# Two products with one adjacency matrix: v turned on VectorE, wide sums held in PSUM, narrow rounds among the wide ones, e centered at the start

**Trace summary.** One profiled execution on the slowest core, in us unless ns is written; L12 is line 12 of the kernel. 1 busy time (PEld: TensorE's weight loads), 2 busy tenths in 40 slices (PEclk: granted clock), 3 DMA queues, 4 the chain that ended last, 5 costly groups with the idle time before them and its releaser, 6 DMA issues.

```text
span 389.7 us, 12437 instructions
## 1 busy us (share of the span) xinstructions
PE 373.7 (96%) x5826; PEld 221.8 (57%) x5826; DVE 289.6 (74%) x339; ACT 60.0 (15%) x157; POOL 39.6 (10%) x50
## 2 busy tenths in 40 slices
PE   4997999999999999999999999999999999999992
PEld 4663456645654664466456536644664574467982
DVE  6999359965982989398569829883985799298546
ACT  5511300400040013004000400220040004002221
POOL 4746600000000000000000000000000000000055
PEclk9999999999999999999999999999999999999999
DMA  8999999995993899299759939992996699200012
GB/s 273 390 386 382 387 385 385 384 386 200 388 386 143 295 387 384 68 394 386 255 193 387 385 119 333 386 359 84 391 387 226 224 387 385 89 2 2 5 57 81
DMA packets 55603, 108.39 MB, mean 278 GB/s; under 512 B 2528, under 2 KB 3552, under 8 KB 55552
## 3 DMA queue, kind: packets, MB, share of 16 engines
q1 hardware_dynamic: 54976, 107.49, 75.6%
q10 hardware_dynamic: 448, 0.05, 0.1%
q0 software_dynamic: 128, 0.07, 0.1%
HBM read 106.29 MB, written 1.31 MB: 276 GB/s over the span
## 4 chain that ended last, share of the span: by engine, by line
PE 88%; SPq 6%; DMA 3%; DVE 1%; ACT 1%; issue 0%
PE v_sum L571 41%; PE h_sum L600 32%; PE h_sum L627 8%; SPq L194 5%; DMA work<-adj_dram 3%; PE h_sum L614 2%; PE v_sum L614 2%; PE v_flip L579 1%; SPq L191 1%; PE h_sum L671 1%; PE v_sum L671 1%; PE v_sum L627 0%; PE h_sum L697 0%; DVE fin L510 0%; DVE h_acc L474 0%
## 5 line engine op out<-in xcount | busy, mean ns | idle before, releaser
L407 DVE STREAM_TRANSPOSE work<-work 128x1024 f32<-128x1024 f32 x200 | 227.6, 1207 | 0.0
L571 PE MATMUL v_sum<-work,e 128*64 128x256 f32 x1600 | 178.8, 381 | 1.6 <-DMA work<-adj_dram 1.6
L571 PEld LDWEIGHTS v_sum<-work,e 128*64 128x64 f32 x1600 | 112.6, 137 | 67.1 <-issue 10.0
L600 PE MATMUL h_sum<-work,v_rep 32*64 32x512 f32 x2304 | 125.9, 589 | 0.6 <-ACT v_rep L340 0.6
L600 PEld LDWEIGHTS h_sum<-work,v_rep 32*64 32x64 f32 x2304 | 51.3, 132 | 70.5 <-issue 69.8
L421 DVE TENSOR_TENSOR h_acc<-h_sum,h_acc 128x512 f32<-128x512 f32 (+1 forms) x64 | 31.2, 550 | 72.1 <-PE h_sum L600 59.5
L332 ACT COPY v_t<-v_sum 128x256 f32<-128x256 f32 x10 | 3.7, 372 | 261.6 <-PE v_sum L571 261.6
L280 POOL TENSOR_TENSOR work<-work,gamma 128x512 f32<-128x512 f32 x4 | 5.1, 1270 | 330.5 <-DVE work L489 330.5
L627 PE MATMUL h_sum<-work,v_rep 32*64 32x256 f32 x1184 | 37.2, 377 | 0.0
L627 PEld LDWEIGHTS h_sum<-work,v_rep 32*64 32x64 f32 x1184 | 27.9, 131 | 7.0 <-issue 3.5
L346 ACT COPY v_rep<-v_flip 32x256 f32<-32x256 f32 x80 | 29.0, 363 | 1.2
(11 more groups left out here) (95 smaller groups left out, 136.1 us busy)
## 6 DMA issues: line engine op xcount, KB each, us to landing
work<-adj_dram SPq DMA_DIRECT2D x90, 1024.0 KB, 14.1
work<-adj_dram SPq DMA_DIRECT2D x20, 512.0 KB, 12.0
xr<-x_dram SPq DMA_DIRECT2D x5, 256.0 KB, 4.4
out_dram<-xr SPq DMA_DIRECT2D x8, 128.0 KB, 1.8
out_dram<-xr SPq DMA_DIRECT2D x1, 256.0 KB, 2.1
gamma<-L_gnn_ln_gamma_dram POOLq DMA_DIRECT2D x1, 32.0 KB, 5.0
beta<-L_gnn_ln_beta_dram POOLq DMA_DIRECT2D x1, 32.0 KB, 5.7
w_two<-L_gnn_W_u_dram ACTq DMA_DIRECT2D x1, 16.0 KB, 3.2
```

The lines of the kernel that those rows point to most:

```text
L407: nc.vector.transpose(pair, pair).then_inc(pair_turned, 1)
L571: last = nc.tensor.matmul(v_sum[p % 2][D * h:D * h + D, 0:W // 2], e[:, t, :], work[:, p % 2, t, W // 2 * h:W // 2 * h + W // 2], start=t ...
L600: last = nc.tensor.matmul(h_sum[g][D * h:D * h + D, 0:WIDE * SQ].rearrange("d (b t r) -> d b t r", b=2, r=SQ), v_rep[SQ * g:SQ * g + SQ, s ...
```

**Old kernel.**

| What | Value |
|---|---|
| Median of 3 runs | 391.75 us (390.7 to 391.97) |
| Profiled execution, its own time | 391.52 us |
| Its span | 389.7 us |
| Granted TensorE clock, mean | 0.998 |
| TensorE busy | 373.7 us (96%) |
| VectorE busy | 289.6 us (74%) |
| ScalarE busy | 60.0 us (15%) |
| GpSimd busy | 39.6 us (10%) |
| Chain that ended last | TensorE 88%, SyncE's queue 6%, DMA 3%, VectorE 1%, ScalarE 1% |

**Reference program.**

```python
N, D, NU = 5120, 64, 2048                       # x [N, D], adj [N, N], all float32
h = maximum(layernorm(x), 0)
u = par_u[0] * par_u[1] * (diag_u[:, None] * h[:NU] @ W_u) + h[:NU]
i = par_i[0] * par_i[1] * (diag_i[:, None] * h[NU:] @ W_i) + h[NU:]
e = concatenate([u, i])
s = adj @ (adj.T @ e)
out = (s - mean(s)) * rsqrt(var(s) + 1e-5) * gamma + beta + h     # mean and var over D
return x + out
```

**Modification.** From panel 1 on v is turned by VectorE and copied by ScalarE and GpSimd, in the last panel by VectorE too, to two places in v_rep that take turns. In panels 2 to 9 v is summed in two parts, the first kept by ScalarE and added by VectorE. The wide sums of panels 1 to 8 stay in PSUM. In panels 1 to 7 each of the first eight of sixteen wide rounds is followed by a narrow round; this mixed step stands behind the first eight pairs of the next panel and waits for all twenty pairs of its own. e is centered once, after panel 0, whose v is centered as it is turned; the groups of the end are only transposed. The last eight tiles are scaled and added one by one and stored in two parts.

```diff
--- before.py
+++ after.py
@@ constants, tiles, banks @@
-    WIDE_AT = 4
+    WIDE_AT = 8
...
-        v_rep = sb("v_rep", [P, G, JB, D])
+        v_rep = sb("v_rep", [P, 2, BLOCKS, D])
+        v_t = sb("v_t", [P, BLOCKS // 2, SQ])
+        v_first = sb("v_first", [P, W // 2])
...
+        def rest_sums(p, g):
+            if p in (0, PANELS - 2):
+                return h_sum[g][:, 0:NARROW * SQ]
+            return v_sum[g][:, W // 2:W] if g < 2 else spare[g - 2][:, 0:NARROW * SQ]
+        def v_part(p, h, half_d, g):
+            q = 2 * h + half_d
+            return (v_rep[SQ * g:SQ * g + SQ, p % 2, BLOCKS // 2 * h:BLOCKS // 2 * h + BLOCKS // 2,
+                          SQ * half_d:SQ * half_d + SQ], v_t[SQ * q:SQ * q + SQ])
@@ sync @@
-                        sp.wait_ge(step_done, 2 * (p - 2) + (1 if k < 2 * WIDE // LOAD else 2))
+                        sp.wait_ge(wide_done if k < 2 * WIDE // LOAD else narrow_done, p - 1)
                     load(p, k)
...
@@ gpsimd @@
+            pool.wait_ge(gamma_ready, 1)
+            for p in range(1, PANELS):
+                pool.wait_ge(v_turned, p)
+                at_least(pool, wide_done, p - 1)
+                at_least(pool, narrow_done, p - 1)
+                for g in range(G // 2, G):
+                    for half_d in range(2):
+                        rows, blocks = v_part(p, 1, half_d, g)
+                        at_least(pool, v_pooled, G * (p - 1) + 2 * (g - G // 2) + half_d)
+                        nc.gpsimd.tensor_copy(rows, blocks).then_inc(v_pooled, 1)
+            pool.wait_ge(v_pooled, G * (PANELS - 1))
...
@@ scalar @@
...
+            def keep_v(p):
+                act.wait_ge(pair_added, PAIRS * p + WIDE_AT)
+                if p < PANELS - 1:
+                    act.wait_ge(narrow_done, p)
+                act.wait_ge(v_turned, p - 1)
+                nc.scalar.copy(v_first[:], v_sum[p % 2][:, 0:W // 2]).then_inc(v_kept, 1)
+            def repeat_v(p):
+                act.wait_ge(v_turned, p)
+                at_least(act, wide_done, p - 1)
+                at_least(act, narrow_done, p - 1)
+                for g in range(G // 2 if p == PANELS - 1 else G):
+                    for half_d in range(2):
+                        rows, blocks = v_part(p, 0, half_d, g)
+                        last = nc.scalar.copy(rows, blocks)
+                last.then_inc(v_ready, 1)
+                for g in range(G // 2):
+                    for half_d in range(2):
+                        rows, blocks = v_part(p, 1, half_d, g)
+                        last = nc.scalar.copy(rows, blocks)
+                last.then_inc(v_ready, 1)
...
@@ vector @@
+            def center_e(c):
+                nc.vector.tensor_reduce(total[:, chunk(c)], e[:, chunk(c), :], AX_X, ALU.add).then_inc(e_summed, 1)
+                dve.wait_ge(e_summed, c + 1)
+                nc.vector.scalar_tensor_tensor(e[:, chunk(c), :], over_d(total[:, chunk(c)]), -1.0 / D, e[:, chunk(c), :],
+                                               ALU.mult, ALU.add).then_inc(e_centered, 1)
...
+            def turn_v(p):
+                dve.wait_ge(pair_added, PAIRS * (p + 1))
+                at_least(dve, v_ready, 2 * (p - 1))
+                at_least(dve, v_pooled, G * (p - 1))
+                rows = v_t[:].rearrange("p j c -> p (j c)")
+                if p == 1:
+                    dve.wait_ge(v_flipped, 1)
+                    nc.vector.transpose(rows, v_sum[1][:, 0:W // 2]).then_inc(v_turned, 1)
+                else:
+                    dve.wait_ge(v_kept, p - 1)
+                    nc.vector.tensor_tensor(rows, v_sum[p % 2][:, W // 2:W], v_first[:], ALU.add).then_inc(v_added, 1)
+                    dve.wait_ge(v_added, p - 1)
+                    nc.vector.transpose(rows, rows).then_inc(v_turned, 1)
...
             turn(0, 4, PAIRS)
+            for c in range(CHUNKS):
+                center_e(c)
             dve.wait_ge(xr_ready, CHUNKS)
-            for p in range(1, PANELS):
-                if p > 1:
+            take_wide(0)
+            for p in range(1, PANELS - 1):
+                if p == 1:
+                    turn(p, 0, TAKE_AT)
+                else:
                     turn(p, 0, WIDE_AT)
-                take_h(p - 1, 0)
-                turn(p, WIDE_AT if p > 1 else 0, TAKE_AT)
-                take_h(p - 1, 1)
+                    take_narrow(p - 1)
+                    turn(p, WIDE_AT, TAKE_AT)
+                turn_v(p)
                 turn(p, TAKE_AT, PAIRS)
+                if p == 1:
+                    take_narrow(0)
+            last_p = PANELS - 1
+            turn(last_p, 0, WIDE_AT)
+            take_wide(last_p - 1)
+            turn(last_p, WIDE_AT, TAKE_AT)
+            turn_v(last_p)
+            dve.wait_ge(v_turned, PANELS - 1)
+            for g in range(G // 2, G):
+                for half_d in range(2):
+                    rows, blocks = v_part(last_p, 0, half_d, g)
+                    nc.vector.tensor_copy(rows, blocks).then_inc(v_shared, 1)
+            turn(last_p, TAKE_AT, PAIRS)
+            take_narrow(last_p - 1)
...
+            def last_rows(half):
                 dve.wait_ge(fin_rstd, TAIL + half + 1)
-                nc.vector.tensor_tensor(fin_z[:, TAIL, :].rearrange("p (b k d) -> p b k d", b=2, d=D)[:, half],
-                                        last_bank[half][:].rearrange("p (k a d) -> p k a d", a=2, d=D)[:, :, 1],
-                                        over_d(fin[:, 2, TAIL, part]), ALU.mult).then_inc(fin_scaled, 1)
+                for k in range(NARROW // 2):
+                    t = NARROW // 2 * half + k
+                    row = xr[:, 2 * WIDE + t, :]
+                    nc.vector.scalar_tensor_tensor(row, last_bank[half][:, P * k + D:P * k + P], fin[:, 2, TAIL, t:t + 1], row,
+                                                   ALU.mult, ALU.add).then_inc(last_ready, 1)
             last_sum(0)
             last_inverse(0)
...
@@ tensor @@
-            def add_pairs(p, first, end):
+            def add_pairs(p, first, end, split):
+                if first == 0 and p == 1:
+                    pe.wait_ge(e_centered, CHUNKS)
                 if first == 0:
-                    at_least(pe, v_taken, p - 1)
+                    at_least(pe, v_taken, 1 if p > 1 else 0)
+                    at_least(pe, v_turned, p - 2)
+                    at_least(pe, narrow_taken, G * (p - 1) if p > 2 else 0)
+                if first == split:
+                    pe.wait_ge(v_kept, p - 1)
+                    pe.wait_ge(narrow_taken, G * min(p, PANELS - 2))
                 for u in range(first, end):
                     if p == 0:
                         pe.wait_ge(first_in[u], 16)
-                    elif 2 * u % LOAD == 0:
+                    elif 2 * u % LOAD == 0 or u == first:
                         pe.wait_ge(adj_in[p % 2][2 * u // LOAD], 16 * (p // 2 + p % 2))
+                    part = v_sum[p % 2][:, 0:W // 2] if u < split else v_sum[p % 2][:, W // 2:W]
                     for t in range(2 * u, 2 * u + 2):
                         for h in range(2):
-                            last = nc.tensor.matmul(v_sum[p % 2][D * h:D * h + D, 0:W // 2], e[:, t, :],
+                            last = nc.tensor.matmul(part[D * h:D * h + D], e[:, t, :],
                                                     work[:, p % 2, t, W // 2 * h:W // 2 * h + W // 2],
-                                                    start=t == 0, stop=t == T - 1)
+                                                    start=t in (0, 2 * split), stop=t in (2 * split - 1, T - 1))
                     last.then_inc(pair_added, 1)
...
+            def block_of(p, g, j):
+                if p == 0:
+                    s = (g - j) % G
+                    return v_rep[SQ * g:SQ * g + SQ, 0, JB * s + j // G, :]
+                return v_rep[SQ * g:SQ * g + SQ, p % 2, j, :]
+            def wide_sums(p, g, j, first, end):
+                for h in range(2):
+                    last = nc.tensor.matmul(
+                        h_sum[g][D * h:D * h + D, 0:WIDE * SQ].rearrange("d (b t r) -> d b t r", b=2, r=SQ),
+                        block_of(p, g, j), wide_rows(p, h, g, j), start=p < 2 and first, stop=p in (0, PANELS - 2) and end)
+                return last
...
+            def narrow_sums(p, g, k):
+                for h in range(2):
+                    j = BLOCKS // 2 * h + k
+                    last = nc.tensor.matmul(
+                        rest_sums(p, g)[D * h:D * h + D].rearrange("d (t r) -> d t r", r=SQ),
+                        block_of(p, g, j), rows_of(p, 2 * WIDE, NARROW, g, j), start=k == 0, stop=k == BLOCKS // 2 - 1)
+                return last
...
+            def both_steps(p):
+                pe.wait_ge(pair_turned, PAIRS * p + PAIRS)
+                pe.wait_ge(v_pooled, G * p)
+                pe.wait_ge(v_ready, 2 * p)
+                if p == 1:
+                    pe.wait_ge(narrow_taken, G)
+                for j in range(BLOCKS):
```

(227 more changed lines are left out.)

69 lines of the change are left out of this document (33 added, 36 removed).

**Predicted.** The prediction took TensorE, busy for 96% of the span, to bound the kernel. Gains of 3.3, 1.4, 1.8 and 0.3 us, together 6.8 us, with about 1 us coming back, led to 386.0 us, range 382.5 to 389.0.

**Outcome.** New time over old: 0.9896, so faster.

The changed kernel takes 387.23 us (median of four runs, 387.14 to 387.49), the kernel before 391.36 us beside it: a ratio of 0.9896, with a 95% interval of 0.9883 to 0.9909. It is 4.1 us or 1.0% faster, inside the predicted range, 1.2 us above the predicted time.

The account below looks back on a forecast made before the run.

Parts of the forecast that it names:

- v's transposes, 3.3 us: TensorE in each panel: removing the transposes of v saves 0.37 us, nine of ten times, 3.3 us.
- Mixing, 0.2 us in each of seven panels: Narrow rounds inside the wide ones on TensorE: 0.2 us less in each of seven panels, 1.4 us.
- The wait ahead of the first mixed step, 1 us: Ahead of the first mixed step: about 1 us lost, as it needs panel 1's narrow sums from a late VectorE.
- The last half step, taken as even: Last panel: copies for the last half step come about 5 us after v's last pair, as before; no gain.
- The end's groups as transposes, 1.8 us: Tail: two pairs of centering groups, 1.98 us each, take an estimated 1.1 us as transposes, together 1.8 us less.
- The finish by tile, 0.3 us: End of the kernel: finishing tile by tile saves an estimated 0.3 us.
- Centering e hides: After panel 0: centering e, ten operations, an estimated 8 us, hides behind the first wide step of 13.92 us.
- v's chain holds in time: Later panels: VectorE's 5.6 us and ScalarE's 5.2 us fit into 7.2 us before the mixed step, over 1 us spare.
- The way to slower that the prediction named: v's chain over 1 us later than reckoned stalls eight panels by 1.5 us each, about 397 us; slower 0.05.

**Why the prediction was right, and where its terms were off.**

The time fell from 391.36 to 387.23 us because TensorE, which bounded the kernel before, has less to do between its stages and at the end. By the traces, 1.97 us were saved in panels 2 to 9 and 2.75 us behind them. Undisturbed, a panel went from 35.49 to 34.79 us: 0.37 us for the two transposes of v; 0.14 us because the pairs between two steps are no longer parted (13.96 + 3.60 became 17.42 us); 0.19 us because the narrow and the wide step stand side by side (13.92 + 3.64 became 17.37 us). Over panels 2 to 9 that is 4.9 us (279.96 us before, 275.02 us in the run whose loads were cut to a quarter). Two transposes put back in eight panels brought 3.7 us back; 17 us more work for VectorE brought nothing.

- **v's transposes, 3.3 us: right,** and a little small, since taking them out also joins the pairs. The prediction had nothing for that.
- **Mixing, 0.2 us in each of seven panels: the size came out by luck, from another cause.** The prediction held that narrow rounds cost less among wide ones. With the eight narrow rounds ahead of the wide ones an undisturbed step takes the same 17.37 us. What gains is that the two steps are neighbours; the rounds need not alternate.
- **What took 3.0 us back was not in the sum.** TensorE waits for its own instructions in the mixed steps, most in two panels, whose steps took 18.76 and 18.57 us. Of the 4.9 us that the steady panels gained, 1.97 us were left. With adj's loads cut to a quarter from panel 2 on, the same TensorE program took 384.13 instead of 387.23 us, and each step 17.37 us. A wide and a narrow round together have 64 weight loads and products in 1.29 us, 50 per us; a wide round alone 37 and the pairs 18. In the kernel before, wide rounds, pairs and narrow rounds took turns, so that a fast stretch was soon followed by a slow one; there every wide step after the first took 13.92 us, and none was longer. With the narrow rounds first (256 instructions in 3.64 us, 70 per us) the loss grew to 5.3 us and the time to 389.47 us; with the shortened loads that order took 383.89 us, as the mixed one. So mixing is worth 2.2 us here, all of it from late instructions; that it uses them up more evenly is the likely reason.

  Counting TensorE's records shows the lack directly. In its two long gaps it stood still after 5569 and 6593 of its instructions, with the narrow rounds first after 5313 and 6337. These counts differ by multiples of 256, so it always stops at the same place in a block of 256. The packet that ended the gap at 5569 began when TensorE was at instruction 5512; with the shortened loads the same packet began at 5326, which leaves 243 instructions, an estimated 4.9 us at 50 per us and 3.5 us at 70. TensorE resumed 2.4 us after the packet's beginning, so both are enough, and the faster rate leaves less to spare.

  The Trainium skill, "Runtime: NRT & Kernel Launch", section "Instruction fetch mechanics", says that each engine fetches its instructions in blocks of 16 KiB (256 instructions) through a DMA queue of its own while it executes. The trace agrees on the block: 45 packets, 0.74 MB, and gaps at counts that differ by multiples of 256. The section calls the cost of passing from block to block "mostly hidden"; here, with all DMA engines loading adj, 3.0 us of it were not, and the measurement decides.
- **The wait ahead of the first mixed step, 1 us: it did not come.** The step started at 81.31 us, where the pairs ended.
- **The last half step, taken as even, began 0.82 us earlier** after v's last pair (3.74 instead of 4.56 us). The copies of v were estimated at 5 us after that pair; the first set was there after 3.6 us, since VectorE had caught up with most of its delay and turned v 1.9 us after the pair. The half step now begins as the narrow step ahead of it ends; before, VectorE's additions stood between the two:

```profile
353.99 3.72 PE h_sum L627 x128
...
357.74 0.77 DVE h_acc L421 x2
...
358.55 0.45 PE v_sum L614 x4
```

- **The end's groups as transposes, 1.8 us: right.** Each pair of groups fell from 1.98 to 1.03 us, and products put back cost 1.95 us.
- **The finish by tile, 0.3 us: nothing.** From the first square of the last tiles to the end of the span it takes 6.73 us, before 6.55 us.
- **Centering e hides, and v's chain holds in time: right.** The first wide step takes 14.09 us, 0.1 us more than before, the pairs follow it at once, and no mixed step waited for VectorE, ScalarE or GpSimd. Each copy took 0.40 us, not 0.36.

The predicted time was 1.2 us too low, and that it was no further off is luck. The predicted gain was 5.8 us. It left out the 3.0 us of late instructions, and it missed gains of an estimated 2.5 us: 1.0 us for the pairs joined, 1.0 us for the wait that didn't come ahead of the first mixed step, 0.5 us for the last half step. The two errors nearly cancelled. The way to slower that the prediction named, 1.5 us in each of eight panels, adds up to 398 rather than 397 us; no such stall came.

**What to carry to other kernels.**

On an engine that is never idle, count what stands between its stages, and also how often a stage is parted: in these panels two small transposes cost 0.37 us and parting the pairs of tiles about 0.15 us more. When stages with many short instructions are moved together while the DMA engines are full, look for waits put down to "issue" and for packets of the instruction queue that begin shortly before they end. Count the engine's instructions up to each wait: here the counts differed by multiples of 256. If shortened loads make the waits vanish, the instructions came late. Spreading the short instructions among longer ones can then help even where it changes nothing in the engine's own time: here it was worth 2.2 us.

**What the runs showed of the hardware.**

TensorE's weight loads resumed 2.4 to 2.5 us after a 16 KB packet of its instruction queue had begun, in four gaps: at 199.43 and 233.70 us in the changed kernel, at 193.70 and 228.76 us with the narrow rounds first. With the loads of adj cut to a quarter the same packets began earlier (2.0 and 7.3 us after the start of a step instead of 4.8 and 11.0 us) and took about as long. What holds back their beginning was not tried; only that the load of adj decides it. A 128x128 transpose of float32 by the identity costs TensorE about half of a product of that size (eight transposes 1.03 us, eight products, 16 instructions in the trace, 1.98 us).
